# Moving the third block's routing steps and the gathered-row additions of blocks 1 and 2 to earlier steps of a mixture-of-experts layer

## What was changed

The front of block 3 begins at slot step 10 and not 14, so that its offset 14 falls on step 24 and not 28. The additions of blocks 1 and 2 are listed 8, 7, 8, 7 and 7, 6, 7, 6 steps sooner; the third block's stay. The square root of block 3's variances stands on GpSimd ahead of the fifth tile of scatter(2) and not ahead of the seventh.

```diff
 HEAD, TAIL = 21, 11
-ROOT_AT = {1: 7, 2: 6}
+ROOT_AT = {1: 7, 2: 4}
 MOMENTS_AT = 45
-FIRST, SECOND, THIRD = 2, 13, 14
-COMBINE = {1: (47, 50, 54, 57), 2: (61, 64, 68, 71), 3: (3, 6, 8, 11)}
+FIRST, SECOND, THIRD = 2, 13, 10
+COMBINE = {1: (39, 43, 46, 50), 2: (54, 58, 61, 65), 3: (3, 6, 8, 11)}
```

## The program it belongs to

```python
x = x + 0.5 * ffn(layernorm(x))
x = x + attention(layernorm(x))        # 16 heads of 16
x = x + 0.5 * ffn(layernorm(x))

# ffn: 16 experts, each token takes the best 4
probs = softmax(x @ gate_w.T)
topk_w, topk_idx = top_k(probs, 4)
topk_w = topk_w / sum(topk_w)
act = silu(x @ w1[e]) * (x @ w3[e])    # 256 -> 128, twice
out = sum over the token's 4 experts of topk_w * (act @ w2[e])
```

## The kernel as it stood

| what | value |
|---|---|
| time, median of 3 runs | 1548.91 us (1546.71 to 1551.55) |
| the profiled execution's own time | 1546.45 us |
| its span | 1543.9 us |
| mean granted TensorE clock | 0.961 |
| PE busy | 1403.4 us (91%) |
| VectorE (DVE) busy | 1030.4 us (67%) |
| ScalarE (ACT) busy | 775.7 us (50%) |
| GpSimd (POOL) busy | 641.6 us (42%) |
| indirect scatters, GpSimd | x192, 190.1 us busy |
| indirect gathers, GpSimd | x192, 196.6 us busy |

### One profiled run, no edit

One profiled execution on the slowest core, in us unless ns is written; L12 is line 12 of the kernel. 1 busy time (PEld: TensorE's weight loads), 2 busy tenths in 40 slices (PEclk: granted clock), 3 DMA queues, 4 the chain that ended last, 5 costly groups with the idle time before them and its releaser, 6 DMA issues. The chain is left out here.

```text
span 1543.9 us, 30240 instructions
## 1 busy us (share of the span) xinstructions
PE 1403.4 (91%) x9668; PEld 951.4 (62%) x9668; DVE 1030.4 (67%) x2784; ACT 775.7 (50%) x1317; POOL 641.6 (42%) x679
## 2 busy tenths in 40 slices
PE   4899999999978769999999999999698999999997
PEld 4777888888856622333333333333277888888886
DVE  5665636465788768888788788786167564444667
ACT  4412666555225524676566566567451245655530
POOL 3371342776645460222222222223235407077665
PEclk9999999999989967999999999999789999999999
DMA  7651566887325920353334343200131228488873
GB/s 257 206 225 63 177 203 194 265 255 234 109 62 167 240 86 1 54 70 45 43 43 64 45 60 43 42 3 2 43 104 66 96 82 249 151 261 254 248 232 109
DMA packets 159211, 198.94 MB, mean 129 GB/s; under 512 B 18180, under 2 KB 132440, under 8 KB 159064
## 3 DMA queue, kind: packets, MB, share of 16 engines
q1 hardware_dynamic: 140632, 146.67, 36.3%
q0 software_dynamic: 18432, 50.36, 10.4%
HBM read 105.21 MB, written 91.49 MB: 127 GB/s over the span
## 5 line engine op out<-in xcount | busy, mean ns | idle before, releaser
L1629 ACT ACTIVATE attn_prob<-attn_b_ps 128x1024 f32<-128x1024 f32 (+3 forms) x352 | 303.7, 870 | 204.1 <-PE attn_b_ps L1835 202.8
L506 POOL DMA_INDIRECT xs_dram<-ffn_xn,ffn_index x192 | 190.1, 990 | 244.9 <-DVE ffn_index L783 188.6
L1815 PE MATMUL attn_a_ps<-k_rows,q_rows 96*128 96x512 bf16 (+3 forms) x768 | 246.3, 349 | 23.7 <-DVEq L1667 7.3
L520 POOL DMA_INDIRECT ffn_gathered<-ys_dram,ffn_index x192 | 196.6, 1024 | 85.0 <-issue 54.9
L1680 DVE CUSTOM_DVE_ANT_0 attn_scored<-attn_a_ps,mask_wide 128x384 bf16<-128x384 f32 (+2 forms) x384 | 202.8, 556 | 42.8 <-PE attn_a_ps L1815 36.7
L1569 POOL TENSOR_SCALAR_AFFINE_SELECT attn_prob<-attn_prob 128x512 f32<-128x512 f32 x128 | 81.1, 635 | 347.8 <-ACT attn_prob L1629 345.5
L827 DVE TENSOR_TENSOR ffn_xs_lo<-ffn_xt_ps,ffn_xs_hi 128x512 fp32r<-128x512 f32 x144 | 97.8, 679 | 155.9 <-ACT ffn_xs_hi L597 155.2
L1685 DVE TENSOR_REDUCE attn_max_a<-attn_a_ps 128x1 f32<-128x512 f32 (+1 forms) x272 | 180.7, 688 | 29.1 <-PE attn_a_ps L1815 24.4
L1859 PE MATMUL attn_o_ps<-attn_prob,attn_v_now 128*17 128x256 f32 (+1 forms) x2560 | 188.2, 367 | 0.0
L1835 PE MATMUL attn_b_ps<-q_rows,k_rows 98*128 98x512 bf16 (+3 forms) x768 | 187.1, 332 | 0.3 <-ACT attn_prob L1629 0.3
L1815 PEld LDWEIGHTS attn_a_ps<-k_rows,q_rows 96*128 96x128 bf16 x768 | 69.5, 98 | 190.0 <-DVE attn_max_a L1685 70.4
(11 more groups left out here) (212 smaller groups left out, 2673.8 us busy)
## 6 DMA issues: line engine op xcount, KB each, us to landing
ffn_xs<-xs_dram SPq DMA_DIRECT2D x138, 256.0 KB, 3.5
ys_dram<-ffn_y SPq DMA_DIRECT2D x138, 256.0 KB, 2.7
xs_dram<-ffn_y SPq DMA_DIRECT2D x16, 768.0 KB, 11.2
qk_parts<-proj_cut SPq DMA_DIRECT2D x32, 384.0 KB, 3.1
k_rows<-qk_parts SPq DMA_DIRECT2D x96, 128.0 KB, 4.7
q_rows<-qk_parts SPq DMA_DIRECT2D x96, 128.0 KB, 7.2
ffn_w_stage<-in_L_ffn_w_dram SPq DMA_DIRECT2D x64, 128.0 KB, 2.5
x_res<-in_L_attn_x_dram SPq DMA_DIRECT2D x4, 1024.0 KB, 8.1
```

The source lines that it names most:

```text
L506: pool.indirect_dma_start(xs_dram[(b + 1) % 2], bass.IndirectOffsetOnAxis(index[:, b, i, k:k + 1], 0), xn[:, b % 2, i, :], None, bounds_ch ...
L520: pool.indirect_dma_start(gathered[:, t % G_RING, k, :], None, ys_dram[b], bass.IndirectOffsetOnAxis(index[:, b, i, k:k + 1], 0), bounds_c ...
L1629: act.activation(prob[PROB[kt]][:, h:h + heads, prob_at(kt, kt * P):prob_at(kt, S)], b_ps[:, slot, :].rearrange("p (h t) -> p h t", h=head ...
L1815: ins = pe.matmul(a_ps[:, bank, i * keys:end], q_rows[q][0:SROWS, h0 + i, qt * P:(qt + 1) * P], k_rows[q][0:SROWS, h0 + i, first:first + k ...
```

## Measured

Slower: a run takes 1.2% more time than it did.

The kernel after takes 1567.49 us, the median of 4 runs (1560.34 to 1569.71), against 1547.81 us for the kernel before, measured with it. The ratio is 1.0123, 95% interval 1.0076 to 1.0170: slower by about 19.7 us. The profiled execution of after took 1569.71 us, its span is 1567.7 us and its mean granted TensorE clock 0.949.

The account below looks back on a forecast made before the run. TensorE was taken to set the pace in the slot steps. Per layer 7.6 us of stop and 1.7 us of clock make 9.3, 18.6 for two, less 1.5 for lighter later steps: 1566 us, range 1558 to 1573.

Parts of the forecast that it names:

- Where the wait comes from: Step 39: additions follow the gate at about 287.5 us, rows land at about 298.2, so VectorE stands about 10.7 us.
- What TensorE loses by it: Behind VectorE's wait at step 39, TensorE runs on about one step, 3.1 us, and loses 7.6 us.
- The lower clock after the stop: After TensorE's stop the clock reads 0.95 and 0.63 in two stretches of 4 us: 1.7 us of work lost.
- The gain from lighter later steps: Later slot steps, with less work, give back 1.5 us, taken off the 18.6 us for two layers.
- The later additions just in time: Additions after the first have their rows just in time, as gather and additions then move together.

## Afterwards

### Why the prediction was right, and where its terms missed

**The main cause.** The change makes the kernel slower, 1567.49 against 1547.81 us (ratio 1.0123, interval 1.0076 to 1.0170), because it asks for the first block's gathered rows eight slot steps sooner, at step 39, while their supply chain (row numbers, 32 scatters, then the gathers, all on GpSimd in order) starts only four steps sooner. VectorE stands 9.15 us at step 39 of the first layer and 8.8 us at that of the second, and TensorE, which needs the slots that VectorE cuts next, stands behind it for 7.7 and 7.4 us. With the front moved three more steps and the additions left where the change put them, the wait for rows fell from 20.1 to 0.3 us and the kernel took 1551.03 us; with the additions moved and the front left at its old place the wait rose to 42.4 us and the kernel took 1585.46 us in its one run; with the front moved alone it took 1548.65 us. With the second block's additions put back it still took 1564.58 us, so the first block's pair is the one that matters.

**Where the wait comes from: right, and 1.5 us too long.** The prediction took the time between row numbers and landed rows as fixed and compared the two shifts: the additions 8 steps of 3.08 us, the rows 4. It forecast a wait of 10.7 us at step 39; measured were 9.15 and 8.8. In the first layer three small pieces make up the difference. The rows landed 2.9 us after the eighth gather's issue ended, not 3.5, a figure borrowed from the slot loads (0.6 us). Counted from the start of step 39's gate, that issue ended 12.8 us sooner than before, not 12.3 (0.5 us). And VectorE made the first of the additions in the middle of its wait, as the first tile's rows came earlier (0.48 us).

**What TensorE loses by it: right in kind, and right in size by luck.** The prediction let TensorE run on without newly cut slots for one step, 3.1 us, and so forecast a loss of 7.6 us; the trace shows 7.68 and 7.4. But VectorE stood 9.15 and 8.8 us, so TensorE could only make up 1.5 and 1.4 us, half of what was assumed. The wait that was 1.5 us too long and the run-ahead that was 1.6 us too long cancelled. That one engine's standing becomes another's is what the Trainium skill, page "Trainium Architecture — The Big Picture", section "Inside one NeuronCore", leads one to look for: each engine has its own instruction stream and they meet only at semaphores. The trace agrees: TensorE went on 4.0 us past the end of the gate of step 39 (285.8 to 289.8 us) and then stopped at a wait for VectorE's cut. Of these 4.0 us only some 1.5 count as run-ahead, since the additions and the cut stand behind the gate even when the rows are there: with the front three steps sooner still the cut ended at 290.7 us, 2.5 us after the end of the gate.

**The lower clock after the stop: right in kind, too small.** The prediction put 1.7 us on each layer, from a stretch in the attention in which TensorE had stood for only 0.29 and 1.17 us; by busy time, 2.54 x 0.05 + 4.00 x 0.37, that stretch gives 1.6. In the kernel after, TensorE was busy 2.50 us at 0.50 and 4.00 us at 0.69 in the first layer and 3.92 us at 0.52 in the second: 2.50 x 0.50 + 4.00 x 0.31 = 2.5 us and 3.92 x 0.48 = 1.9 us lost, 4.4 us in all against 3.4. TensorE had stood for over 7 us before each of them. The Trainium skill, page "TensorE: Matmul & The Clock Gate", Part 1, says that the clock has two states, 1.2 and 2.4 GHz, and follows how busy the engine has been. The trace agrees: 0.50 and 1.00 of full speed are these levels, and the values between, 0.53 and 0.69, are means of stretches that would contain both.

**The gain from lighter later steps: wrong.** 1.5 us were taken off for VectorE's emptier steps behind step 51. No run shows such a gain: with the front three steps sooner still, so that the rows were in time for the early additions, the two layers took 730.8 us against 731.1 before. TensorE set the pace of those steps already: in the kernel before it was busy 3.91 to 4.00 of every 4 us between 322 and 350 us.

**The later additions just in time: nearly.** The prediction gave them no wait. Of the 20.1 us that VectorE waited for rows, 2.1 us are two small waits in the second layer, 1.25 us at the third pair of block 1 and 0.83 us at the first of block 2.

The sum of the corrected terms: TensorE's wait grew by 17.2 - 2.1 = 15.1 us and the clock took 4.4, together 19.5 us, where the prediction had 15.2 + 3.4 - 1.5 = 17.1. Measured were 18.8 us by which the two layers' stretches are longer (7.7 and 11.1) and 19.7 us between the medians. Layer by layer it fits less well: 10.2 us of such costs against 7.7 in the first, 9.3 against 11.1 in the second. For the first layer the trace of the kernel before shows most of the reason. There TensorE stood twice for late slot loads, which it did not do in this layer of the kernel after:

```profile
353.02 0.66 PE L996 MATMUL ffn_xt_ps<-ident,ffn_xs 128*128 128x128 f32 x4 [1.40 <-DMA ffn_xs<-xs_dram]
...
367.53 0.66 PE L996 MATMUL ffn_xt_ps<-ident,ffn_xs 128*128 128x128 f32 x4 [1.34 <-DMA ffn_xs<-xs_dram]
```

From the gate of step 59 to that of step 65 the kernel before took 23.06 us and the kernel after 18.94, so 4.1 us of the loss came back; at the gate of step 59 the kernel after was 10.8 us behind, counted from each kernel's first gate. So part of the agreement of the two sums, 19.5 and 18.8 us, is chance. Why the loads were late there, and the second layer's difference, stay open.

### What to carry to other kernels

Before a consumer on an in-order engine is moved sooner, follow its producer chain back to the last thing that can move, and compare the two shifts in time: here the additions moved 8 steps, their rows 4, and that difference of 12.3 us, less the slack that the rows had before, is about what VectorE stood (9.15 us). TensorE set the pace, and moving VectorE's light work sooner won nothing that the times show: 1551.03 us with the front seven steps sooner and so the rows in time, 1548.65 us with only the front moved, against 1547.88 us before. A stop costs more than its own length: after the two stops of 15.1 us together TensorE worked at a granted clock of 0.50 to 0.69 for a while, 4.4 us more.

### What the runs showed of the hardware that was not expected

The stretch between the layers, which the change doesn't touch, took 647.3 to 648.9 us in the profiled executions of four kernels and 654.8 and 654.7 us in those of two (the kernel after, and the one with the front three steps sooner still). Some 5 us of it lie in the attention, and the granted clock goes with it. Cut into twelve stretches of 45 us from the attention's first scores, the clock reads below 1.00 as follows:

| kernel | attention's stretches below 1.00, without the first |
|---|---|
| before | 0.96, 0.96, 0.96, 0.96 |
| front and block 1's additions moved | 0.96, 0.96, 0.96, 0.96 |
| additions moved, front at its old place | 0.96, 0.96, 0.96, 0.96 |
| front moved, additions at their old steps | 0.92, 0.98, 0.98, 0.96 |
| after | 0.94, 0.91, 0.92, 0.93 |
| after, with the front three steps sooner still | 0.96, 0.94, 0.90, 0.92, 0.92 |

By these stretches the same attention code lost 45 x 0.16 = 7 us of full clock before and 45 x 0.30 = 13.5 us after. So a section's time can differ by some 5 us between two executions though its own code is the same. The spans of the two profiled executions differ by 1567.7 - 1543.9 = 23.8 us, where the layers differ by 18.8: the stretch between adds 7.5 and the 2.4 us by which the slot steps began sooner go off. Each kernel has one such profile, and the two slow courses belong to the two kernels in which the front and both blocks' additions were moved; whether the kernel or the single execution decides isn't shown. What sets the one or the other course of the clock was not tried and stays open.
